# A graph network of four layers on one core: gate products of x left open in PSUM, the recurrent cell in two parts, first one-hots ahead of the table

### Which function is being tuned?

```
x = layernorm(x + L0(x, src, dst))              # GAT with 4 heads, then a GRU cell, then elu
x = layernorm(x + L1(x, src, dst))              # Chebyshev (K = 3), then a GATv2 with one head
x = layernorm(x + L2(x, edge_attr_2, ...))      # spline convolution
x = layernorm(x + L3(x, edge_index, beta))      # AGNN

# in L0, behind the attention sum agg (3125 x 128):
gi = agg @ W_ih.T + b_ih;  gh = h @ W_hh.T + b_hh
r = sigmoid(i_r + h_r);  z = sigmoid(i_z + h_z);  n = tanh(i_n + r * h_n)
return elu((1.0 - z) * n + z * h)
# in L1, twice: unnL(x) = segment_sum((x * Dinv)[src], dst) * Dinv
```

### Which lines change?

Three things, all around layer 0's end and the starts of cheb0 and cheb1.

1. The products of x with `w_x` no longer follow their partner. Those of groups 0 to 5 are issued by PE behind the last one-hot products of pass gat, ahead of the mend, each group into a bank of its own (0 to 5), and stay open there; the last tile's goes to bank 6 when the first block is ready. All transposes use bank 7. The products with `w_agg` are added later in the order of `GATE_ORDER`, in which two groups are transposed ahead of their products from group 3 on. ACT takes each group from PSUM with a sigmoid for the first 64 columns of a tile and a copy for the other 64.
2. The cell and the layer norm, split into `center` and `normalize`, are done in two parts: early, tiles 0 to 15, and late, tiles 16 to 24. Their steps alternate. The copy of X to `aggn` stands behind the split of the table.
3. For cheb0 and cheb1 the first two chunks' sources are loaded and their one-hots made behind the pass before; PE waits for a new semaphore, `parts_ready`, before it uses the table's parts.

```diff
+    GATE_ORDER = [(what, g) for g in range(3) for what in ("transpose", "gates")] + \
+        [("transpose", 3), ("transpose", 4), ("gates", 3), ("gates", 4)] + \
+        [("transpose", 5), ("transpose", 6), ("gates", 5), ("gates", 6)]
...
+                def load_sources(name, k, b, t0):
+                    if k >= 2 or name in LEAD:
+                        if hots_n.n:
+                            sp.wait_ge(last_hot_ready, hots_n.at(-1))
+                    elif k == 0:
+                        sp.wait_ge(last_hot_ready, hots_n.at())
+                    hots_n.up()
+                    n = PE_COLS[name]
+                    sp.dma_start(src16[:, b, 0:n * NP], srcT_dram[bass.ds(t0 + L - n, n), :]
+                                 .rearrange("t p -> (t p)").partition_broadcast(P)).then_inc(src16_in[b], SLOT)
+                def first_sources(name):
+                    load_sources(name, 0, 0, 0)
+                    load_sources(name, 1, 1, L)
+                def load_lead(name):
+                    if hots_n.n:
+                        sp.wait_ge(last_hot_ready, hots_n.at())
+                    load_sources(name, 0, 1, PE_COLS[name] - L)
...
-                        if k < CH - 1:
-                            load_sources(k + 1, 1 - b, t0 + L)
+                        if k < CH - 1 and (k or name in LEAD):
+                            load_sources(name, k + 1, 1 - b, t0 + L)
...
+                first_sources("cheb0")
                 store_table(tab_cheb_dram[0], tabf[:, 0:J * D])
                 run_pass("cheb0")
+                first_sources("cheb1")
...
+                    pe.wait_ge(parts_ready, ORDER.index(name) + 1)
...
+                def x_gates(groups):
+                    for g in groups:
+                        for a, j in enumerate(GROUPS[g]):
+                            pe.matmul(ps[0:NP, g, a * P:(a + 1) * P], tile_T(smallT, j)[0:D + 1, :], w_x[:, :],
+                                      start=(a == 0), stop=False)
...
+                    if name == "gat":
+                        pe.wait_ge(half_taken, halves.at())
+                        x_gates(range(last))
...
-                for tiles in GROUPS:
-                    pe.wait_ge(block_ready, tiles[-1] // LS + 1)
-                    in_groups(transposes, [tiles])
-                    all_copied()
-                    in_groups(gates, [tiles])
+                place = {step_: group.n + i + 1 for i, step_ in enumerate(GATE_ORDER)}
+                pe.wait_ge(block_ready, 1)
+                x_gates([last])
+                for what, g in GATE_ORDER:
+                    tiles = GROUPS[g]
+                    if what == "transpose":
+                        pe.wait_ge(block_ready, tiles[-1] // LS + 1)
+                        if g:
+                            pe.wait_ge(group_copied, place["transpose", g - 1])
+                        for a, j in enumerate(tiles):
+                            ins = pe.transpose(ps[:, 7, a * NP:(a + 1) * NP], aggn[:, j, :], ident[0:NP, 0:NP])
+                    else:
+                        pe.wait_ge(group_copied, place["transpose", g])
+                        for a, j in enumerate(tiles):
+                            ins = pe.matmul(ps[0:NP, g, a * P:(a + 1) * P], tile_T(bigT, j), w_agg[:, :],
+                                            start=False, stop=(a == len(tiles) - 1))
+                    ins.then_inc(group_in_psum, 1)
+                    group.up()
+                all_copied()
...
+                def first_hots(name):
+                    for k in range(2):
+                        last_hot(k, k, name)
...
+                first_hots("cheb0")
+                for what, g in GATE_ORDER:
+                    tiles = GROUPS[g]
+                    act.wait_ge(group_in_psum, group.up())
+                    if what == "transpose":
+                        nc.scalar.activation(bigT[:, columns(tiles)], ps[:, 7, 0:len(tiles) * NP], ACT.Copy)\
+                            .then_inc(group_copied, 1)
+                        continue
+                    made_ = ps[0:NP, g, 0:len(tiles) * P].rearrange("p (j c) -> p j c", c=P)
+                    to = aggn[:, tiles[0]:tiles[-1] + 1, :]
+                    nc.scalar.activation(to[:, :, 0:2 * D], made_[:, :, 0:2 * D], ACT.Sigmoid)
+                    nc.scalar.activation(to[:, :, 2 * D:4 * D], made_[:, :, 2 * D:4 * D], ACT.Copy)\
+                        .then_inc(group_copied, 1)
+                early, late = slice(0, 4 * GT), slice(4 * GT, J)
+                apply(ACT.Tanh, work[:, early, :])
+                apply(ACT.Exp, work2[:, early, :])
+                apply(ACT.Tanh, work[:, late, :])
+                apply(ACT.Sqrt, nodew[:, 7, early])
+                apply(ACT.Exp, work2[:, late, :])
+                apply(ACT.Sqrt, nodew[:, 7, late])
                 sum_pass("cheb0")
+                first_hots("cheb1")
...
-                    vec.tensor_copy(low, rest).then_inc(vec_done, 1)
-                    settle()
+                    vec.tensor_copy(low, rest).then_inc(parts_ready, 1)
+                    if name in LEAD:
+                        first_hots(name)
+                def first_hots(name):
...
+                def center(js):
...
+                def normalize(ready, js):
...
+                first_hots("cheb0")
...
+                def candidate(js, g):
+                    vec.wait_ge(group_copied, copied_at["gates", g])
+                    vec.tensor_tensor(work[:, js, :], aggn[:, js, 0:D], aggn[:, js, 3 * D:4 * D], ALU.mult)\
+                        .then_inc(vec_done, 1)
+                    settle()
+                    vec.tensor_tensor(work[:, js, :], work[:, js, :], aggn[:, js, 2 * D:3 * D], ALU.add)\
+                        .then_inc(vec_for_act, 1)
...
+                candidate(early, 3)
+                state(early)
+                candidate(late, last)
+                elu(early)
+                center(early)
+                state(late)
+                normalize(vec_done, early)
+                vec.tensor_tensor(tabD[:, early, :], X[:, early, :], over(per_node(DINV, early), D), ALU.mult)
+                elu(late)
+                center(late)
+                normalize(vec_done, late)
+                vec.tensor_tensor(tabD[:, late, :], X[:, late, :], over(per_node(DINV, late), D), ALU.mult)\
+                    .then_inc(vec_for_sync, 1)
+                begin_pass("cheb0", tabD, 2)
                 vec.tensor_copy(aggn[:, :, 0:D], X[:, :, :])
-                begin_pass("cheb0", tabD, 2)
                 sum_pass("cheb0")
+                first_hots("cheb1")
```

88 lines of the change are left out of this document (29 added, 59 removed).

### What did one profiled run look like?

How to read it: one execution, slowest core, us unless ns; L and a number is a source line. 1 busy time by engine, 2 the same in 40 slices (tenths; PEclk the granted TensorE clock), 3 DMA queues, 4 the chain that set the end, 5 groups by cost and what they waited for, 6 DMA issues and landing times.

```text
span 2608.2 us, 51551 instructions
## 1 busy us (share of the span) xinstructions
PE 1944.9 (75%) x20425; PEld 1698.5 (65%) x20425; DVE 1824.3 (70%) x4953; ACT 894.1 (34%) x861; POOL 1740.8 (67%) x1625
## 2 busy tenths in 40 slices
PE   2778775559995399956888956588888888589990
PEld 1778775349995399955888952255555555589990
DVE  7699999145553255542799874488888888599975
ACT  0377765125443154432344534100000000144542
POOL 7777774437775677765667753577777777467773
PEclk7888887569998699975999985699999999799995
DMA  6233332112221122211412213311111111232221
GB/s 234 57 125 124 117 111 89 56 39 65 76 66 35 46 65 77 65 36 50 151 51 64 65 36 143 124 49 50 50 49 50 50 50 47 90 125 65 66 60 21
DMA packets 83703, 194.91 MB, mean 75 GB/s; under 512 B 30960, under 2 KB 49816, under 8 KB 79746
## 3 DMA queue, kind: packets, MB, share of 16 engines
q1 hardware_dynamic: 31650, 139.14, 14.8%
q0 software_dynamic: 51936, 54.27, 10.8%
HBM read 107.92 MB, written 85.39 MB: 74 GB/s over the span
## 4 chain that ended last, share of the span: by engine, by line
POOL 25%; DVE 14%; issue 13%; PE 9%; DMA 2%; ACT 1%; DVEq 0%; POOLq 0%; ACTq 0%
POOL edges_d L600 17%; PE ps L712 7%; POOL rows L600 6%; DVE edges_d L1287 3%; DVE bigT L1354 2%; PE ps L853 2%; POOL starts_dram L603 2%; POOL agg L600 1%; DVE agg L1079 1%; DVE smallT L1079 1%; DVE aggn L1079 1%; DVE prod L1637 1%; DVE logit L1643 1%; DVE prod L1640 1%; DVE rows L1107 1%
## 5 line engine op out<-in xcount | busy, mean ns | idle before, releaser
L712 PE MATMUL ps<-nodes,edges_d 125*128 125x160 bf16 x7140 | 499.4, 234 | 92.4 <-ACT edges_d L895 88.7
L712 PEld LDWEIGHTS ps<-nodes,edges_d 125*128 125x128 bf16 x7140 | 498.2, 98 | 93.7 <-ACT edges_d L895 91.1
L600 POOL DMA_INDIRECT edges_d<-tab_y_dram,attr x425 | 432.1, 1017 | 180.7 <-issue 129.2
L600 POOL DMA_INDIRECT rows<-tab_cheb_dram,src_i x374 | 412.1, 1102 | 174.7 <-issue 112.2
L712 PE MATMUL ps<-nodes,aggn 125*128 125x180 bf16 (+2 forms) x3546 | 395.2, 244 | 122.1 <-DVE rows L1107 63.1
L759 PE MATMUL ps<-edges_d,scan 125*125 125x480 bf16 x1700 | 363.7, 371 | 106.3 <-DVE edges_d L1737 106.3
L1107 DVE COPY_PREDICATED rows<-picks,ps 125x192 f32<-125x192 uint16 (+4 forms) x880 | 353.5, 403 | 82.1 <-issue 41.6
L759 PEld LDWEIGHTS ps<-edges_d,scan 125*125 125x125 bf16 x1700 | 227.8, 137 | 243.2 <-DVE edges_d L1737 110.4
L712 PE MATMUL ps<-nodes,agg 125*128 125x180 bf16 (+2 forms) x3564 | 336.1, 243 | 63.0 <-DVE rows L1107 63.0
L712 PEld LDWEIGHTS ps<-nodes,aggn 125*128 125x128 bf16 x3546 | 292.4, 101 | 128.7 <-DVE rows L1107 62.8
L712 PEld LDWEIGHTS ps<-nodes,agg 125*128 125x128 bf16 x3564 | 283.6, 101 | 68.5 <-DVE rows L1107 54.7
(11 more groups left out here) (334 smaller groups left out, 3146.5 us busy)
## 6 DMA issues: line engine op xcount, KB each, us to landing
src<-srcT_dram SPq DMA_DIRECT2D x70, 437.5 KB
scan_dram<-scan SPq DMA_DIRECT2D x17, 1700.0 KB
scan_dram<-scan SPq DMA_DIRECT2D x34, 425.0 KB
tab_y_dram<-edges_d SPq DMA_DIRECT2D x5, 2880.0 KB, 8.2
scanD_dram<-scan SPq DMA_DIRECT2D x34, 400.0 KB
starts_dram<-scan SPq DMA_DIRECT2D x2, 3400.0 KB, 14.0
edges_d<-tab_y_dram,attr POOLq DMA_INDIRECT x425, 2.6
src<-srcT_dram SPq DMA_DIRECT2D x18, 375.0 KB
```

Source lines behind the costliest of these rows:

```text
L600: pool.indirect_dma_start(o, None, table, bass.IndirectOffsetOnAxis(index, 0)).then_inc(s, SLOT)
L712: ins = pe.matmul(columns_ps[:, i, 0:PICKS * w], hots_[b][lot][:, i * NP:i * NP + P], parts_[:, part, at:at + PICKS * w], start=(lot == 0 ...
```

### What were the times without the change?

| | us |
|---|---|
| median of 3 runs | 2605.67 |
| lowest and highest | 2603.86 to 2609.76 |
| the profiled execution | 2609.88 |
| its span, first to last instruction | 2608.2 |
| busy in the span: PE, DVE, POOL, ACT | 1944.9, 1824.3, 1740.8, 894.1 |
| gates of layer 0, first transpose to last copy | 490.1 to 537.9 |
| cell and layer norm, to the end of the table | 537.9 to 557.6 |
| cheb0's and cheb1's first gather by POOL | 560.5 and 884.2 |

### What was expected?

The bound was taken to change by stage among POOL, DVE and PE. Gates 13.3, cell 2.2, starts 2.0, 3.0 and 4.0, table 0.6 less, 1.1 more: 24.0 less, 2581.7 us median; range 2577 to 2592.

### Did it help?

The edit saved 1.0% of the run time.

| | before | after |
|---|---|---|
| median of the runs, us | 2606.69 (2603.86 to 2609.76, 4 runs) | 2580.52 (2576.59 to 2582.32, 4 runs) |
| profiled execution, its span | 2609.88, 2608.2 | 2578.79, 2577.1 |

The ratio is 0.9897, with an interval of 0.9885 to 0.9909: 26 us less, where 24.0 less and 2581.7 had been predicted. So the time came out as forecast. By its parts the forecast did less well: the gates and the cell together gave 5.8 us more than forecast (21.3 instead of 15.5), while the starts of the passes gave less and the moved source loads cost more than it had.

The account below looks back on a forecast made before the run.

Parts of the forecast that it names:

- Products of x: End of gat: 24 products moved into PE's idle time ahead of line 735, 17.2 us in all, would cost nothing.
- Gates: Gates stage: with x products gone the backlog goes, last copy at 524.6 instead of 537.9, 13.3 us less.
- Last gates 8 to 9 us behind the last block: Sign of being right, in the gates: last gates copied 8 to 9 us behind the last block instead of 21.8.
- Cell: Recurrent cell: sigmoid off the path, two parts instead, table 17.5 us behind the gates instead of 19.7, 2.2 less.
- Starts: Starts of cheb0 and cheb1: PE begins earlier, POOL's buffer waits vanish, 2.0 and 3.0 us less, plus 2.0 per pass.
- The pacing term: Within cheb0 and cheb1: POOL's faster gathers begin some three chunks sooner, 2.0 us less per pass, between 0 and 3.2.
- SP: Moved source loads: table lands 0.3 us sooner in each; loads behind the last store delay the local fetch, 0.5 in all.
- One of the prediction's signs of being wrong: Behind the passes: the local rows landing more than 2 us after their issue would show the forecast wrong.
- Hots under the sums: Behind gat and cheb0: one-hots made early on DVE delay POOL's scatter by 0 to 0.65 us, taken as 0.3 each.
- The second rival: Behind gat and cheb0: POOL's scatter waits for the whole batch of hots, 4.2 us each, giving 2589.5; chance 0.09.
- POOL's start: Chebyshev passes: gathers keep their mean, so 4.0 us, perhaps 5.0 too, are lost; 2585.7 to 2590.7; chance 0.16.
- The slower case: In the passes: DVE and POOL fall into another phase, gathers lengthen, 44 us more, 2625.9; chance 0.02.

Follow-up runs that it names:

- The two last experiments on the gates: The kernel before with both products of each gate pair at 33 weight rows, or both at 128; single times 2600.06 and 2591.09 us against 2607.98.
- the experiment: The changed kernel with the cell over all 25 tiles at once instead of two parts; 2578.78 us, ratio 0.9892 to the kernel before.
- x first: The kernel before with each group's four products of x ahead of the four with w_agg, one start and one stop; 2600.35 us against 2604.63.
- 33 rows twice: The kernel before with only the first 33 rows of bigT and w_agg in each pair's first product; single time 2600.06 us against 2607.98.
- 128 rows twice: The kernel before with 128 rows of bigT and the identity replacing smallT and w_x in each pair's second product; single time 2591.09 us against 2607.98.

### Why was the prediction right, and where it was wrong?

**Sum: right, by terms that erred both ways.** 24.0 predicted, 26 measured in the medians. In the profile the gates and the cell gave 5.8 more than forecast, the starts 1.5 less (7.5 instead of 9.0), and the source loads and hots cost 3.8 net, where 0.5 had been forecast. That makes 25.0, and with the 0.5 of the rest the 25.5 above. That the errors nearly cancel is luck.

**Products of x: cost nothing, as said.** The reason held (line 735 has become 759, 456.66 against 457.08), and the cover was wider than reckoned, as the products took 10.6 us instead of 17.2.

**Gates: the mis-sized term.** The step "24 x 0.72" and "four products of 2.9" took the duration of a product out of a row in which kinds alternate, and carried it to a stretch in which they don't. A product costs 0.43; 0.29 of the old 0.72 was the change from 128 rows to 33 or back. Predicted was a last copy 10 us behind the start of block five (524.6 against 514.6), measured 5.2. Of the 4.9 between, two groups in 3.44 instead of 5.8 make 2.4; the last five products in 1.26 instead of 3.6 make 2.3, of which 1.45 (5 x 0.29) are the rows again and the rest the clock, which stood at 0.99 from 517 on. The forecast had kept 0.50 to the end. "Last gates 8 to 9 us behind the last block" was wrong for the same reason: it is 3.6 (521.27 against the end of the block at 517.70). The Trainium skill (TensorEngine Tiling (Array Packing), Tiling Modes) lists modes with 128, 64 and 32 rows to a tile and says that a change of the tiling mode drains TensorE; it states no price. The two last experiments on the gates fit it, at 0.29 us a change, and so does it that 125 rows beside 128 cost nothing; but no run shows which mode a product is in. The prediction had passed it over.

**Cell: the size nearly right, the worth of the two parts not.** The cell is 3.0 us shorter behind the last gates, 2.2 were forecast. The forecast took the sigmoid and its table load off the path, put the two parts in their place, and worked out one figure for both, 17.5 behind the gates; it never priced the whole cell without the sigmoid. That is 16.8, by the experiment, so the sigmoid and its load are the gain, and the two parts are worth 0.1. All table loads were hidden, as the schedule said, the two added ones too; yet what the parts gained by overlap they paid in repeated instructions and in the 2.79 us of waiting for the early tanh. The schedule had put that tanh behind the last gates without asking what it would give earlier; the run with it moved says 1.9.

**Starts: waits gone, but less gained.** "2.0 and 3.0 us less" fell short: from the first gather to the 23rd it was 1.2 and 1.3 us less. The waits did vanish, but the first 22 gathers grew from 22.5 to 23.3 us, and from 21.7 to 23.3 in cheb1. DVE's scan of the first chunk now comes beside them; the row at 566.99 shows a gather of 2.32 us. Before, the scan came beside the 24th, in the timeline:

```profile
592.65 1.82 DVE L1354 TENSOR_TENSOR_SCAN bigT<-bigT 125x800 f32<-125x800 f32 x1
593.00 2.24 POOL L600 DMA_INDIRECT rows<-tab_cheb_dram,src_i  x1 [0.30 <-issue]
```

Both gathers end some 0.75 us behind the end of their scan (569.31 against 568.56, 595.24 against 594.47); the last section says what all of them show. The pacing term, 2.0 each within 0 to 3.2, came out at 2.2 and 2.9 (the other 165 gathers take 1103 ns in the mean instead of 1117, and 1095 instead of 1113). Together 3.4 and 4.1 in the profile, 3.3 to 5.6 over the seven kernels with early starts, against 4.0 and 5.0.

**SP.** "The table may land sooner, 0.3 in each": nothing, 2.93 us before and after. "0.5 in all" for the loads behind the last store: too small. In the changed kernel's timeline the loads follow the store at once, behind gat, and the fetches come late:

```profile
462.41 0.33 SPq L520 DMA_DIRECT2D scan_dram<-scan  x1
462.79 1.39 SPq L494 DMA_DIRECT2D src<-srcT_dram  x2
...
469.17 0.94 POOL L613 DMA_INDIRECT local<-scan_dram,mend_get_i  x1 [43.72 <-DMA scan_dram<-scan]
472.72 0.16 DVE L1492 TENSOR_TENSOR small<-small,local 125x4 f32<-125x4 f32 x1 [11.88 <-DMA local<-scan_dram,mend_get_i]
...
813.98 0.94 POOL L613 DMA_INDIRECT local<-scanD_dram,mend_get_i  x1 [11.10 <-DMA scanD_dram<-scan]
817.14 0.19 DVE L1521 TENSOR_TENSOR mended<-local,ps 125x32 f32<-125x32 f32 x1 [8.30 <-DMA local<-scanD_dram,mend_get_i]
818.16 1.23 POOL L616 DMA_INDIRECT scanD_dram<-mended,mend_put_i  x1 [3.24 <-DVE mended L1521]
```

The seven kernels without early sources and the two with them behind the fetch issue it 5.7 to 5.8 us behind gat's last turn, the five with them right behind the store 6.7 to 6.9, so the store itself lands 1.0 us later. The bound had been set on the fetch, not on the store. Behind cheb0 it is 0.8 (8.8 and 9.6), and there the fetch too lands 0.6 later (3.15 us from its issue to its use instead of 2.54). Behind gat the fetch takes 0.8 longer in two profiles of five than in the other three, for which no cause was found. One of the prediction's signs of being wrong thus showed, the local rows more than 2 us behind their issue: 2.6 behind gat and 2.2 behind cheb0, where it had read 1.6.

**Hots under the sums.** "0.3 each": the scatter takes 0.20 us longer in both places. Behind gat nothing of that is seen, as the sums start 3.62 us behind the mended rows, and 3.62 to 3.83 in the other kernels without early hots (3.53 in the first profile before). Behind cheb0 the 0.83 of the table is the fetch's 0.6 and the scatter's 0.2. The timeline shows the batch and the scatter behind gat in the changed kernel:

```profile
478.89 5.12 DVE L1121 TENSOR_SCALAR edges_d<-src,lot_f 125x1754 bf16<-125x1754 f16 x8
...
479.82 1.22 POOL L616 DMA_INDIRECT scan_dram<-mended,mend_put_i  x1 [9.71 <-DVE mended L1509]
482.59 0.98 POOL L613 DMA_INDIRECT agg<-scan_dram,end_i  x1 [1.56 <-DMA scan_dram<-mended,mend_put_i]
```

The scatter took 1.22 us within the batch, 1.02 without it. The second rival, that it would wait for all eight hots, is out: it would have been done no earlier than 484.0, the batch's end, and was done at 481.04. The Trainium skill (SBUF — State Buffer, Who interferes with whom) speaks of a block for the length of an instruction, not of a batch, and a hot lasts 0.64 (5.12 / 8). The trace fits that: the scatter began inside a hot, and its 0.20 more is less than one.

**The other rivals.** POOL's start was not all that counts: the pacing gain is there. The slower case needed longer gathers in the whole pass; they became longer for the first 22 only, by 0.8 us in cheb0 and 1.7 in cheb1.

### What carries over to other kernels?

Take the duration of an instruction from a row whose neighbours are like those it will have: a product between products of another number of rows (33 and 128) cost 0.72 us, the same product among its like 0.43. Where PE is the bound at small products, order them by the number of rows before anything else is moved; in this kernel that order alone, x first, took 10 of the 21 us off the stage. When two parts of a chain are proposed, price the whole chain too, without what else leaves it: here the parts were worth 0.1 us, and the sigmoid that left with them 2.8. And when transfers are moved behind a store, ask what they do to that store's landing and to whoever waits for it, not only to the transfer that is issued next.

### What did the runs show of the hardware?

- A change between 128 and 33 weight rows in neighbouring products costs 0.29 us at the 1.2 GHz level; one between 128 and 125 costs nothing, nor does a change of tensors, or adding to columns just written (the run with 33 rows twice does both at 0.43 a product).
- The granted clock rose to 0.99 from 517 on, behind transposes and products that had run without a gap from 513.09, in a stage in which it had been 0.50 throughout; the last five products took 1.26 us, where five at 0.43 would be 2.2. In the kernel before and in the one with 33 rows twice PE was busy for 4.00 of the 4 us from 517 to 521, and the clock stayed at 0.50 behind them; in the one with 128 rows twice, busy for 3.27 of these, it was 1.00 from 521 to 525. What tells these apart was not tried.
- Two source loads issued 0.4 us behind a store of 1.7 MB delay its landing by 1.0 us; those behind the table's store change nothing in its 2.93.
- What a gather of POOL pays beside a scan of DVE (1.82 us) depends on which began first. In the timelines of the Chebyshev passes 32 gathers begin inside a scan before the change and 32 after it; each ends 0.75 us behind the scan's end, so that they take 1.42 to 2.46 us. Those that begin up to 0.94 us ahead of a scan take 0.94 to 1.02.
- The same holds for a hot (0.67 us). Of the 145 gathers of these passes that begin inside one, before and after the change, the 18 in its first 0.09 us take the usual 0.94. Each of the others ends 0.8 or 1.05 us behind the hot's end, which makes 1.3 to 1.62 us for one that begins in the first 0.4 us of the hot, and 0.94 to 1.18 for one that begins later, as beside the batch of eight.
